# A hybrid SSM, attention and FFN kernel on eight cores: some steps stand elsewhere in the order tables of its two roles

## The chip, the cores and the metric

The kernel runs as one program on the 8 cores of one Trainium2 chip. Nothing is exchanged between the cores. The metric is the time on the device, in microseconds, of the slowest core. An execution is also profiled: for it the trace gives the span of each core (first to last instruction) and the clock that TensorE was granted.

## The reference

Input x has shape 4 x 1024 x 128. Four blocks with residuals follow each other, each on a layer norm of x:

```python
x = x + mamba(_layernorm(x), ...)      # L0_attn_a: conv, selective scan over T = 1024, gate, W_out
x = x + ffn(_layernorm(x), ...)        # L0_ffn
x = x + attn(_layernorm(x), ...)       # L0_attn_b: mixes the batch only within the first 16 positions
x = x + ffn(_layernorm(x), ...)        # the same weights again

def mamba(x):
    x_b, z = split(x @ W_in)                       # 2 x 256 channels
    xc = silu(conv_b + causal_conv4(x_b, conv_w))
    delta_raw, B, C = split(xc @ W_xproj)          # 8 + 16 + 16
    delta = softplus(delta_raw @ W_dt + b_dt)
    h_t = exp(delta * A) * h_{t-1} + delta * B * xc    # 256 channels x 16 states
    return ((h . C) + D * xc) * silu(z) @ W_out

def ffn(x):
    h = silu(x @ w1.T * s1) * (x @ w2.T * s2)      # 128 -> 512, ternary weights
    h = gelu(h @ h1.T * sh1)                       # 512 -> 512
    h = gelu(h @ h2.T * sh2)                       # 512 -> 512
    return h @ w3.T * s3                           # 512 -> 128
```

The attention block uses, of each sequence, only its first 16 positions; the other positions get just the output bias `ob`.

## The kernel before

**Tiling.** Channels lie on the 128 partitions (the 256 inner channels in two tiles), time runs along the free dimension. Two cores share one of the four sequences. The even core has the first 512 positions, the odd core the last 512. An even core is in the role `FIRST`, an odd one in the role `SECOND`.

**Even cores** split their half again into two parts of 256 positions: `A` (with front `M`: norm, convolution, projections) and `B` (front `N`). Beside them they carry a small piece `S` (the 4 x 16 first positions of all sequences, which the attention needs) through the scan and the first FFN, and then the attention `T`. The 16 states are done in eight pairs. Of pair `p` of half `A` there are: `A.B{p}` and `A.C{p}` on TensorE (a row of B or C spread over the partitions, by a product with a column of `pick`), `A.cc{p}` on ScalarE (copy of C to `cs`), `A.dec{p}` on ScalarE (decays), `A.u{p}` and `A.scan{p}` on VectorE, `A.g{p}` on GpSimd (times C) and `A.sum{p}` on TensorE (adds the pair to y). Half `B` has the same.

**Odd cores** have to know the state at the end of the first 512 positions. Piece `P` computes it: `P.E{n}` on ScalarE (L753), `P.V{n}` mostly on GpSimd (L575), `P.acc{n}` on VectorE (L1024). Their own 512 positions are scanned whole (`X.u`, `X.scan`, `X.sum`), and the last state in two halves (`A.scanh`, `B.scanh`, `B.gh`, `B.sum`). From `A.out` on both roles run the FFNs of two parts of 256 positions.

**FFN steps** of piece q: `gp`/`vp` (first products), `si`, `mu`, `hi`/`lo` (the rounded value and its remainder), `h` (product with h1, 16 matmuls for tiles 0 and 1), `gt`/`ge` (gelus), `hh`, `gg`, `dn`, `fres`. `S.h0` is the first product with h1 of the small piece.

**Weights.** The FFN weights arrive in four parts in the memory that the scans use later. `C.wh{k}` casts part k to the rounded type, `C.wl{k}` makes its remainder, `C.rest{k}` adds up its size. The first scan waits for all four remainders. `C.count` and `C.known` find out whether remainders are zero, and TensorE then takes the exact branch of the FFN products.

**The order.** Each engine runs its steps in the order of a table: the strings `FIRST[engine]` and `SECOND[engine]`. Waits on semaphores stand in the steps and are computed from the tables. So a table only sets the order on its engine. `C.warm{n}` is n % 10 products of 128 columns whose result nobody reads; from 100 on they are placed late in the program (`LATER`).

**Near and far.** The code of an odd core lies in two places: the first `NEAR[engine]` steps ahead of the code for the even cores, the rest behind it. Between them an engine makes a far jump:

```python
NEAR = {"pe": 27, "act": 24, "dve": 28, "pool": 10}
def near_part(engine):
    return SECOND[engine].split()[:NEAR[engine]]
def far_part(engine):
    return SECOND[engine].split()[NEAR[engine]:]
```

**Waits that matter here** (in the units of the engines): `A.scan0` waits for `C.wl0` to `C.wl3`, `A.dec0` and `A.u0`; `S.ss` waits for `S.cut`, which follows `S.exps`; `h.B{p}` waits for `h.cc{p-1}` and `h.C{p}` for `h.scan{p-1}`; `S.gt`/`S.ge` wait for `S.h`; `P.re{d}` waits for `P.ab{d}`; `P.B{p}` (p < 2) for `P.ab{p}` and `P.re{p}`; `P.dl` for `P.sl` and both `P.re`; `M.dl` for `M.sl`; `M.bdr` for `M.xp`; `B.sum` for `B.gh`; the late warm products for the last two `P.acc`.

Of the kernel before, what the change touches and what calls it, by code (L numbers as in the profile page):

```python
# [39 lines left out]
def offsets(parts):  # L40
# [19 lines left out]
    "pe": """  # L60
C.warm6 S.cent C.taps S.var C.warm1 S.px1 S.px0 S.pz1 M.cent S.pz0 S.xp M.var S.dt1 S.dt0 S.B M.px1 M.px0 M.pz1 C.warm4 M.pz0
C.warm2 M.xp C.warm6 M.dt1 M.dt0 C.warm1 C.warm4 N.px1 S.C N.px0 N.pz1 N.xp A.B0 A.C0 S.sum A.B1 N.pz0 A.C1 A.B2 S.out A.C2 A.B3
A.C3 A.sum0 A.B4 S.fm0 N.dt1 N.dt0 A.C4 S.fv0 A.sum1 A.B5 A.C5 C.warm107 C.count A.B6 A.sum2 S.gp1 S.vp0 S.gp0 A.C6 S.vp1 A.sum3
A.B7 A.C7 A.sum4 B.B0 C.warm104 B.C0 A.sum5 B.B1 S.gp3 S.gp2 A.sum6 B.C1 S.vp3 A.sum7 S.vp2 B.B2 B.C2 S.h0 B.B3 C.warm102 B.C3
A.out B.B4 B.sum0 S.h2 S.h3 B.C4 B.B5 B.sum1 B.C5 S.hh0 B.sum2 B.B6 B.sum3 B.C6 S.hh3 S.hh2 A.fm0 B.B7 S.dn0 A.fv0 T.co B.sum4
T.vo B.C7 B.sum5 T.ci B.sum6 T.vi B.sum7 A.gp1 A.vp1 T.k T.v A.vp0 T.q A.gp0 T.kk T.vv A.gp3 A.vp3 A.vp2 A.gp2 T.ck B.out T.vk
B.fm0 T.vit B.fv0 T.qq0 T.rep T.cq0 T.vq0 B.vp1 B.gp0 B.vp0 B.gp1 T.logit0 A.h0 B.vp3 B.gp2 T.pt0 B.gp3 B.vp2 T.att0 A.h2 T.qq1
A.h3 T.cq1 T.vq1 B.h0 T.logit1 B.h2 B.h3 A.hh0 B.hh0 B.hh3 T.pt1 B.hh2 T.att1 A.hh2 T.qq2 A.hh3 T.cq2 B.dn0 T.vq2 B.fm1 T.logit2
B.fv1 A.dn0 T.pt2 B.gp5 T.diff B.vp5 B.gp4 B.vp4 T.att2 B.vp7 T.ow B.gp7 B.vp6 B.gp6 A.fm1 A.fv1 B.h4 B.h7 B.h6 A.gp5 A.vp4
A.vp5 A.gp4 B.hh4 B.hh7 A.vp7 A.gp7 A.gp6 A.vp6 B.hh6 A.h4 A.h7 A.h6 B.dn1 A.hh4 A.hh6 A.hh7 A.dn1  # L70
""",
# [37 lines left out]
C.warm103 B.sum A.sum C.count B.out A.out B.fm0 A.fm0 B.fv0 A.fv0 B.vp0 B.gp0 B.gp1 B.vp1 A.gp1 A.vp1 A.gp0 A.vp0 B.vp2 B.vp3
B.gp3 B.gp2 A.vp3 A.gp3 A.gp2 A.vp2 B.h0 B.h3 B.h2 A.h0 B.hh0 A.h3 A.h2 B.hh2 B.hh3 A.hh0 B.dn0 A.hh3 A.hh2 B.fm1 A.dn0 B.fv1  # L110
A.fm1 A.fv1 B.vp5 B.gp5 B.gp4 B.vp4 A.vp5 B.gp7 B.vp7 A.gp5 B.vp6 B.gp6 A.vp4 A.gp4 A.vp7 A.gp7 A.vp6 A.gp6 B.h4 B.h7 B.h6 A.h4
A.h7 A.h6 B.hh4 A.hh4 B.hh7 A.hh7 B.hh6 A.hh6 B.dn1 A.dn1
# [1858 lines left out]
```

How the kernel before makes its waits and increments, by code:

```python
        def by_role(e, k, common, first, near, second):  # L446
            e.wait_ge(role_in, 16)
            is_first = e.to_reg(e.value_load(role_sb[0:1, 0:1]))
            common()
            e.br_eq(is_first, 0, on_true=f"near_{k}", on_false=f"__if_{k}_true")
            with nc.body(f"near_{k}", valid_engines=[e.engine]):
                e.sem_inc(arrived, 1)
                near()
                e.br(f"__if_{k}_false")
            for half, program in (("true", first), ("false", second)):
                with nc.body(f"__if_{k}_{half}", valid_engines=[e.engine]):
                    if program is first:
                        e.sem_inc(arrived, 1)
                    program()
                    e.br(f"role_{k}_end")
            nc.switch_bb(f"role_{k}_end")
# [3 lines left out]
        @block.sync  # L466
        def _(sp):
            sp.dma_start(role_sb[:, :], role).then_inc(role_in, 16)
            sp.dma_start(x_extra[:, :], extra).then_inc(extra_in, 16)
            sp.dma_start(w_in[:, :], w_x).then_inc(wx_in, 16)
            sp.wait_ge(ident_in, 16)
            sp.wait_ge(cols_in, 16)
            sp.dma_start(x_own[:, :], own).then_inc(own_in, 16)
            sp.dma_start(M[:, P:FRONT_MATS], mats[:, P:FRONT_MATS]).then_inc(mats_in, 16)
            sp.wait_ge(arrived, 4)
            for k in range(WPARTS):
                sp.dma_start(staged[:, k * WPART:(k + 1) * WPART], fmats[:, k * WPART:(k + 1) * WPART]).then_inc(w_in_parts[k], 16)
```

## Time and profile before

| | us |
|---|---|
| median of 3 runs (lowest to highest) | 197.64 (196.93 to 199.48) |
| the profiled execution | 197.44 |
| its longest span (core 5) | 195.6 |
| spans of all cores | 189.2 to 195.6 |
| on core 5: TensorE busy | 144.9 (74%) |
| VectorE busy | 138.1 (71%) |
| ScalarE busy | 110.8 (57%) |
| GpSimd busy | 88.6 (45%) |

Spans and busy times come from one profiled execution. The busy share of an engine is an average over stages with different limits: up to about 128 us the scans run, behind them the FFNs. TensorE's busy time is that of pipelined matmuls. DMA is used up to about 22 us for inputs and weights and at the end for the result.

### The profile page before, as it was taken

Reading aid. Unit: us, or ns where it says so; the run is one execution under the profiler, and the core shown is the slowest. Engines: PE = TensorE matmul, PEld = TensorE weight load, DVE = VectorE, ACT = ScalarE, POOL = GpSimd, SP = SyncE. Lnnn points to the kernel's source line nnn. Section 1 sums busy time; section 2 is a strip of 40 time slices with the busy share of each in tenths; the row PEclk is TensorE's granted clock in tenths of the full one; section 3 lists DMA queues with packets and bytes.
Section 4 is the critical chain, followed back from the end, with each engine's and each line's share of the span. In section 5 each row is a group of like instructions: output and inputs, shape, how many; then the busy total and the mean of one; then the engine's idle time right before and its main releaser. Section 6 shows DMA issues by size and latency. Waiting matters only on the chain. (4 is left out here: it accounts for less than half of the span.)

```text
span 195.6 us, 2036 instructions; the slowest of 8 cores (189.2 to 195.6 us)
## 1 busy us (share of the span) xinstructions
PE 144.9 (74%) x564; PEld 88.9 (45%) x564; DVE 138.1 (71%) x243; ACT 110.8 (57%) x195; POOL 88.6 (45%) x50
## 2 busy tenths in 40 slices
...
GB/s 106 175 277 304 92 0 0 7 7 0 0 0 2 0 0 0 2 0 0 3 0 0 0 0 0 0 0 0 2 5 0 0 3 0 0 0 3 0 4 57
DMA packets 1973, 5.13 MB, mean 26 GB/s; under 512 B 227, under 2 KB 867, under 8 KB 1956
## 3 DMA queue, kind: packets, MB, share of 16 engines
...
q8 instruction: 8, 0.13, 0.3%
...
## 5 line engine op out<-in xcount | busy, mean ns | idle before, releaser
L590 POOL TENSOR_TENSOR U<-U,cs 128x1024 f32<-128x1024 f32 x15 | 37.0, 2475 | 9.7 <-DVE U L1088 8.6
L1406 PE MATMUL PS<-U,M 128*128 128x512 f32 x64 | 39.4, 761 | 2.7 <-POOL U L590 1.7
L575 POOL TENSOR_TENSOR EP<-EP,one_role 128x1024 f32<-128x1024 f32 x14 | 33.0, 2369 | 13.6 <-ACT EP L753 13.5
L1088 DVE TENSOR_TENSOR_SCAN U<-A,state,PS 128x512 f32<-128x512 f32 x30 | 36.5, 1262 | 0.4
L1406 PE MATMUL PS<-front_rounded,pick 96*128 96x512 f32 x32 | 15.3, 568 | 14.1 <-DVE U L1088 13.8
L787 ACT ACTIVATE A<-front,a_neg 128x512 f32<-128x512 f32 x32 | 21.1, 712 | 6.0 <-DVE U L1088 6.0
L1406 PE MATMUL PS<-fb,WH 128*128 128x256 f32 x160 | 21.8, 288 | 3.5 <-DVE fb L1181 2.4
L1406 PEld LDWEIGHTS PS<-U,M 128*128 128x128 f32 x64 | 15.6, 246 | 18.7 <-issue 13.2
L1406 PE MATMUL PS<-one_role_rounded,pick 96*128 96x512 f32 x16 | 10.5, 667 | 17.7 <-DVE EP L1024 17.7
L1406 PE MATMUL PS<-fa,WH 128*128 128x256 f32 x160 | 22.3, 288 | 1.2 <-DVE fa_t L1187 1.0
L1406 PEld LDWEIGHTS PS<-fb,WH 128*128 128x128 f32 x160 | 20.3, 195 | 4.7 <-DVE fb L1181 3.2
L753 ACT ACTIVATE EP<-one_role,a_neg 128x512 f32<-128x512 f32 x32 | 20.8, 711 | 2.5 <-issue 1.4
L1406 PEld LDWEIGHTS PS<-fa,WH 128*128 128x128 f32 x160 | 20.5, 196 | 1.8 <-DVE fa_t L1187 1.3
L1072 DVE TENSOR_TENSOR PS<-front,PS 128x1024 f32<-128x1024 f32 x16 | 19.3, 1220 | 2.2 <-PE PS L1406 1.1
L1024 DVE SCALAR_TENSOR_TENSOR EP<-EP,PS 128x512 f32<-128x512 f32 x32 | 20.3, 677 | 0.1
L794 ACT ACTIVATE cs<-PS 128x512 f32<-128x512 f32 x16 | 9.3, 590 | 18.7 <-PE PS L1406 18.6
L1406 PEld LDWEIGHTS PS<-front_rounded,pick 96*128 96x128 f32 x32 | 6.6, 229 | 23.5 <-issue 22.2
L1406 PEld LDWEIGHTS PS<-one_role_rounded,pick 96*128 96x128 f32 x16 | 4.0, 253 | 27.2 <-DVE EP L1024 26.1
L1216 DVE SCALAR_TENSOR_TENSOR EP<-PS,C,EP 128x256 f32<-128x256 f32 x4 | 1.9, 484 | 16.4 <-PE PS L1406 16.4
L1406 PE MATMUL PS<-front,M 128*128 128x256 f32 (+3 forms) x20 | 10.9, 668 | 1.8 <-DVE front L1146 1.0
L665 ACT ACT_TABLE_LOAD x8 | 10.3, 1283 | 2.9 <-DMA role_sb<-role 2.8
L559 POOL TENSOR_TENSOR WL<-U,WH 128x1280 fp32r<-128x1280 f32 x4 | 11.5, 2910 | 0.1
...
## 6 DMA issues: line engine op xcount, KB each, us to landing
...
```

The lines of the kernel that those rows point to most:

```text
L559: ended(pool.tensor_tensor(WL[:, k * WPART:(k + 1) * WPART], staged[:, k * WPART:(k + 1) * WPART], WH[:, k * WPART:(k + 1) * WPART].bitcas ...
L575: ended(pool.tensor_tensor(EP[:, n % NE, :, :], EP[:, n % NE, :, :], FP.dx[:, :, :], ALU.mult), "P")
L590: ended(pool.tensor_tensor(u, u, cs[:, n % 2, :].unsqueeze(1).broadcast_to([P, DT, H]), ALU.mult), "X")
L665: act.preload_act_table_set({"ln": "natural_log_exp_and_others", "silu": "silu_and_others", "gelu": "gelu_and_others"}[name])
L753: ended(act.activation(EP[:, n % NE, d, :], later[:, d, :], ACT.Exp, scale=a_neg[:, d, n:n + 1]), "P")
L787: ended(act.activation(A[:, n % NA, d, :], FO.dl[:, d, :], ACT.Exp, scale=a_neg[:, d, n:n + 1]), "X")
L794: ended(act.activation(cs[:, n % 2, :], bank(own_c_bank(n)), ACT.Copy), "X")
L1024: ended(dve.scalar_tensor_tensor(e, e, 1.0, bank(PREFIX_BANKS[n % 2]), ALU.mult, ALU.mult, accum_out=state[:, n, d:d + 1]), "P")
L1072: ended(dve.tensor_tensor(inputs(n), FO.dx[:, :, :], bank(own_b_bank(n)).unsqueeze(1).broadcast_to([P, DT, H]), ALU.mult), "X")
L1088: ended(dve.tensor_tensor_scan(U[:, n % NU, d, :], A[:, n % NA, d, :], inputs(n)[:, d, :], before(n, d), ALU.mult, ALU.add), "X")
L1216: last = dve.scalar_tensor_tensor(dst[:, lo:], F.inner[0][:, lo:], col("s3"), src[:, lo:], ALU.mult, ALU.add)
L1406: return te.matmul(out, w, x, start=start, stop=stop, **kw)
```

## The change

Only the order tables and one number of `NEAR` change.

- Even cores, weights: `C.wh3` on VectorE stands right behind `S.su1` (it stood behind `M.dx`, ahead of `N.bhi`), and `C.wl3` on GpSimd ahead of `S.cut` (it stood behind it).
- Even cores, TensorE: `A.B5` ahead of `A.sum1`; `B.B3` ahead of `S.h0`; the two products of `C.warm102` are left out.
- Odd cores, VectorE: `NEAR["dve"]` is 23, so that the far jump stands between `P.blo` and `P.re0` (it stood between `M.blo` and `P.dl`); `P.bdr` stands behind `M.ch4`.
- Odd cores, ScalarE: `M.re0` ahead of `P.sl`.
- Odd cores, TensorE: `C.warm103` ahead of `B.sum` becomes `C.warm106`; `C.warm103` comes behind `C.count` and `C.warm104` behind `A.fv0`.

```diff
 FIRST["pe"]
-... A.C4 S.fv0 A.sum1 A.B5 A.C5 C.warm107 C.count ...
+... A.C4 S.fv0 A.B5 A.sum1 A.C5 C.warm107 C.count ...
-... B.B2 B.C2 S.h0 B.B3 C.warm102 B.C3 A.out B.B4 ...
+... B.B2 B.C2 B.B3 S.h0 B.C3 A.out B.B4 ...
 SECOND["pe"]
-C.warm103 B.sum A.sum C.count B.out A.out B.fm0 A.fm0 B.fv0 A.fv0 B.vp0 ...
+C.warm106 B.sum A.sum C.count C.warm103 B.out A.out B.fm0 A.fm0 B.fv0 A.fv0 C.warm104 B.vp0 ...
 SECOND["act"]
-... P.ab1 P.se P.sl M.re0 M.ab0 ...
+... P.ab1 P.se M.re0 P.sl M.ab0 ...
-NEAR = {"pe": 27, "act": 24, "dve": 28, "pool": 10}
+NEAR = {"pe": 27, "act": 24, "dve": 23, "pool": 10}
```

VectorE of the even cores, around `S.su1` (the last row of `EP<-one_role,PS` shown first) and behind `M.dx`:

```order
 L1128 TENSOR_TENSOR EP<-one_role,PS 128x1024
+L926 CAST WH<-U 128x1280
 L986 COPY front<-PS 8x256
 L976 CAST front_rounded<-PS 96x256
@@ -53,5 +50,4 @@
 L1141 TENSOR_TENSOR EP<-EP,PS 128x1024 x2
 L1003 TENSOR_TENSOR front<-front 128x512
-L926 CAST WH<-U 128x1280
 L976 CAST front_rounded<-PS 96x256
```

The cast C.wh3 moved from behind `M.dx` (L1003) to ahead of `M.bdr` (L986).

TensorE of the even cores, around `S.h0` (the row of 16 with `WH`); the rows with `pick` are B.B and B.C steps, the one with `mean_w` is C.warm102, `front,M` is A.out:

```order
-L1406 MATMUL PS<-front_rounded,pick 128x256 x4
+L1406 MATMUL PS<-front_rounded,pick 128x256 x6
 L1406 MATMUL PS<-one_role_rounded,WH 128x64 x16
-L1406 MATMUL PS<-front_rounded,pick 128x256 x2
-L1406 MATMUL PS<-mean_w 128x128 x2
 L1406 MATMUL PS<-front_rounded,pick 128x256 x2
 L1406 MATMUL PS<-front,M 128x256 x2
```

B.B3 moved ahead of S.h0 (six matmuls with `pick` there instead of four), and the two warm products are gone.

VectorE of the odd cores, the end of its near part and the start of its far part (P.bdr is L986 on `one_role`, P.re is L991, M.bdr, M.bhi and M.blo are the last three rows of the far part shown):

```order
 L976 CAST one_role_rounded<-PS 96x512
 L981 TENSOR_TENSOR one_role_rounded<-PS,one_role_rounded 32x512
-L991 TENSOR_SCALAR one_role<-PS,C 128x512 x2
-L986 COPY front<-PS 8x512
-L976 CAST front_rounded<-PS 96x512
-L981 TENSOR_TENSOR front_rounded<-PS,front_rounded 32x512
 L455 UNCONDITIONAL_BRANCH
```

The five rows from P.re0 on left the near part; they stand at the start of the far part now, ahead of P.dl (L998).

## Rows read from the trace of the kernel before

**Rows 1.** Cores: span and mean granted TensorE clock of four of the eight

```profile
core 0: 193.4 us, clock 0.894
...
core 3: 194.1 us, clock 0.850
...
core 5: 195.6 us, clock 0.843
core 6: 194.3 us, clock 0.912
```

**Rows 2.** Chain that ended last, core 6, 87 to 111 us: start, length, engine

```profile
88.43 9.52 PE PS L1406 x42
...
98.72 11.41 PE PS L1406 x54
```

**Rows 3.** Timeline of core 0, VectorE: start, length, instruction, idle before it

```profile
28.71 0.43 DVE L986 COPY front<-PS 8x256 f32<-8x256 f32 x1 [2.90 <-PE PS L1406]
...
43.13 1.26 DVE L1057 TENSOR_TENSOR_SCAN U<-A,PS 128x256 f32<-128x256 f32 x2 [1.42 <-ACT A L767]
```

**Rows 4.** Timeline of core 0, GpSimd: C.wl2 and C.wl3

```profile
24.76 2.91 POOL L559 TENSOR_TENSOR WL<-U,WH 128x1280 fp32r<-128x1280 f32 x1 [3.56 <-DVE WH L926]
...
40.08 2.92 POOL L559 TENSOR_TENSOR WL<-U,WH 128x1280 fp32r<-128x1280 f32 x1 [8.85 <-DVE WH L926]
```

**Rows 5.** Timeline of core 6, a cast on VectorE beside GpSimd

```profile
115.54 1.30 DVE L1174 CAST fa<-EP 128x256 fp32r<-128x256 f32 x1
...
114.34 2.35 POOL L583 TENSOR_TENSOR U<-U,cs 128x1024 f32<-128x1024 f32 x1 [0.71 <-DVE U L1057]
```

**Rows 6.** Timeline of core 0, TensorE: A.B2

```profile
48.98 0.77 PE L1406 MATMUL PS<-front_rounded,pick 96*128 96x256 f32 x2 [2.81 <-ACT cs L777]
```

**Rows 7.** Timeline of core 0, VectorE: A.u5

```profile
64.28 1.29 DVE L1038 TENSOR_TENSOR PS<-front,PS 128x512 f32<-128x512 f32 x2 [1.86 <-PE PS L1406]
```

**Rows 8.** Timeline of core 6, TensorE: S.h0 in two pieces, B.B3, C.warm102, B.C3

```profile
85.96 1.08 PE L1406 MATMUL PS<-one_role_rounded,WH 128*128 128x64 f32 x8
88.43 1.36 PE L1406 MATMUL PS<-one_role_rounded,WH 128*128 128x64 f32 x8 [1.40 <-DVE one_role_rounded L1197]
89.61 0.77 PE L1406 MATMUL PS<-front_rounded,pick 96*128 96x256 f32 x2
90.18 1.06 PE L1406 MATMUL PS<-mean_w 128*128 128x128 f32 x4
91.11 0.77 PE L1406 MATMUL PS<-front_rounded,pick 96*128 96x256 f32 x2
```

**Rows 9.** Timeline of core 6, ScalarE: B.cc2 and a gelu of S.h3

```profile
88.86 0.57 ACT L777 ACTIVATE cs<-PS 128x512 f32<-128x512 f32 x1
...
97.65 0.31 ACT L832 ACTIVATE one_role_rounded<-PS,C 128x64 fp32r<-128x64 f32 x1 [0.50 <-PE PS L1406]
```

**Rows 10.** Timeline of core 0, TensorE: second piece of S.h0

```profile
88.32 1.91 PE L1406 MATMUL PS<-one_role_rounded,WH 128*128 128x64 f32 x8 [1.39 <-DVE one_role_rounded L1197]
```

**Rows 11.** Windows of core 0: stretch, length, TensorE busy, granted clock, DMA

```profile
88.00:92.00 4.00, 3.46 (x15) 0.50 0.00 0
```

**Rows 12.** Timelines of cores 0 and 6, VectorE: B.u6 on either

```profile
104.08 1.29 DVE L1038 TENSOR_TENSOR PS<-front,PS 128x512 f32<-128x512 f32 x2
...
105.73 1.29 DVE L1038 TENSOR_TENSOR PS<-front,PS 128x512 f32<-128x512 f32 x2 [1.68 <-PE PS L1406]
```

**Rows 13.** Timeline of core 5, VectorE: P.dl behind the far jump

```profile
37.08 1.23 DVE L998 TENSOR_TENSOR one_role<-one_role 128x1024 f32<-128x1024 f32 x1 [2.22 <-issue]
```

**Rows 14.** Timeline of core 5, ScalarE: P.E0 behind its far jump

```profile
42.97 1.33 ACT L753 ACTIVATE EP<-one_role,a_neg 128x512 f32<-128x512 f32 x2 [1.37 <-issue]
```

**Rows 15.** Timeline of core 3, TensorE: C.warm103, then B.sum and A.sum

```profile
126.48 0.83 PE L1406 MATMUL PS<-mean_w 128*128 128x128 f32 x6
127.32 1.98 PE L1406 MATMUL PS<-U,M 128*128 128x512 f32 x4
```

**Rows 16.** Windows of core 5: stretch, length, TensorE busy, granted clock, DMA

```profile
138.00:142.00 4.00, 4.00 (x23) 0.57 0.01 2
```

More of the change, by code:

```diff
@@ L62 @@
 C.warm2 M.xp C.warm6 M.dt1 M.dt0 C.warm1 C.warm4 N.px1 S.C N.px0 N.pz1 N.xp A.B0 A.C0 S.sum A.B1 N.pz0 A.C1 A.B2 S.out A.C2 A.B3
[L63 to L70, printed above, removed]
+A.C3 A.sum0 A.B4 S.fm0 N.dt1 N.dt0 A.C4 S.fv0 A.B5 A.sum1 A.C5 C.warm107 C.count A.B6 A.sum2 S.gp1 S.vp0 S.gp0 A.C6 S.vp1 A.sum3
+A.B7 A.C7 A.sum4 B.B0 C.warm104 B.C0 A.sum5 B.B1 S.gp3 S.gp2 A.sum6 B.C1 S.vp3 A.sum7 S.vp2 B.B2 B.C2 B.B3 S.h0 B.C3 A.out B.B4
+B.sum0 S.h2 S.h3 B.C4 B.B5 B.sum1 B.C5 S.hh0 B.sum2 B.B6 B.sum3 B.C6 S.hh3 S.hh2 A.fm0 B.B7 S.dn0 A.fv0 T.co B.sum4 T.vo B.C7
+B.sum5 T.ci B.sum6 T.vi B.sum7 A.gp1 A.vp1 T.k T.v A.vp0 T.q A.gp0 T.kk T.vv A.gp3 A.vp3 A.vp2 A.gp2 T.ck B.out T.vk B.fm0 T.vit
+B.fv0 T.qq0 T.rep T.cq0 T.vq0 B.vp1 B.gp0 B.vp0 B.gp1 T.logit0 A.h0 B.vp3 B.gp2 T.pt0 B.gp3 B.vp2 T.att0 A.h2 T.qq1 A.h3 T.cq1
+T.vq1 B.h0 T.logit1 B.h2 B.h3 A.hh0 B.hh0 B.hh3 T.pt1 B.hh2 T.att1 A.hh2 T.qq2 A.hh3 T.cq2 B.dn0 T.vq2 B.fm1 T.logit2 B.fv1
+A.dn0 T.pt2 B.gp5 T.diff B.vp5 B.gp4 B.vp4 T.att2 B.vp7 T.ow B.gp7 B.vp6 B.gp6 A.fm1 A.fv1 B.h4 B.h7 B.h6 A.gp5 A.vp4 A.vp5
+A.gp4 B.hh4 B.hh7 A.vp7 A.gp7 A.gp6 A.vp6 B.hh6 A.h4 A.h7 A.h6 B.dn1 A.hh4 A.hh6 A.hh7 A.dn1
 """,
@@ L84 @@
     "dve": """
-C.pick C.aneg C.conv S.norm C.wh0 C.wl0 S.bhi S.bdr S.blo C.wh1 M.norm S.re1 S.re0 S.dl S.dx S.sd0 S.sd1 C.wh2 S.su1 M.bdr M.bhi
-M.blo S.su0 S.ss0 S.ss1 M.dl S.sg1 S.sg0 M.dx C.wh3 N.bhi A.u0 A.scan0 S.y1 A.u1 A.keep0 S.y0 A.scan1 S.yz A.keep1 A.u2 N.blo
+C.pick C.aneg C.conv S.norm C.wh0 C.wl0 S.bhi S.bdr S.blo C.wh1 M.norm S.re1 S.re0 S.dl S.dx S.sd0 S.sd1 C.wh2 S.su1 C.wh3 M.bdr
+M.bhi M.blo S.su0 S.ss0 S.ss1 M.dl S.sg1 S.sg0 M.dx N.bhi A.u0 A.scan0 S.y1 A.u1 A.keep0 S.y0 A.scan1 S.yz A.keep1 A.u2 N.blo
 A.scan2 C.some S.res A.keep2 A.u3 N.bdr A.scan3 A.u4 A.keep3 A.scan4 S.fn0 A.u5 A.keep4 S.fh0 A.scan5 S.fx0 C.known A.u6 N.dl
```

14 lines of the change are left out of this document (7 added, 7 removed).

## The prediction

> **What bounds the kernel now.** The kernel's time is that of its slowest core, so I read the spans by core first [rows 1]. In the profiled execution core 5 (odd) ends last with 195.6 us, core 6 (even) needs 194.3, core 3 (odd) 194.1 and core 0 (even) 193.4. Four cores of both roles lie within 2.2 us, so no edit to one role alone can move the kernel by more than about 1.3 us: the other role then ends last. The execution took 197.44 us, 1.84 us more than the longest span, and lies 0.20 us under the median of the three runs (197.64). I sum in spans, add 1.84 to get an execution, and 0.20 to get to the median.
>
> Next comes the chain of waits of an even core [rows 2]. From 88.43 us it is TensorE for 9.52 us without a break, then one copy on ScalarE, then TensorE for 11.41 us more. So between 88 and 110 us an even core is held by TensorE's order of work, and this is where the change edits that order. Before that stretch VectorE is busy nearly all the time, so its timeline is what to read there.
>
> For the odd cores I read the timelines of VectorE and ScalarE around the far jump, and TensorE's at the end of the scans.
>
> **Even cores: the last weight part.** Its cast C.wh3 leaves 39.2 us and goes into a pause in which VectorE waits 2.90 us for the projection of M, until 28.71 us [rows 3]. Its remainder C.wl3 on GpSimd ran from 40.08 to 43.00 us [rows 4], and the first scan, which waits for all remainders, began at 43.13 [rows 3]. The row names ScalarE as the releaser, but the end of C.wl3 fits to 0.13 us. With C.wl3 gone from there the first scan needs only its inputs and its decays, both ready at 41.7 us, so it should start near 41.8: 1.3 us sooner.
>
> Is the pause really free? In it GpSimd runs C.wl2, from 24.76 to 27.67 us [rows 4]. A cast of 256 columns took 1.30 us on core 6 and ended at 116.84, while a GpSimd multiply ran from 114.34 to 116.69 [rows 5]. It was held until that one had ended. So I let C.wh3 end at 27.67 + 0.83 = 28.5 us, still before 28.71. C.wl3 then runs 28.6 to 31.5 us, and the memset S.cut behind it ends at about 31.9 instead of 31.2. The small scans S.ss wait for it, some 0.6 us; they have slack, since the work behind them waits until 40 us for N's projection. The Trainium skill, "SBUF — State Buffer", section "Who interferes with whom", says that a two-port cast and a GpSimd instruction exclude each other for a whole instruction. By that rule the pause holds only what is left of it behind C.wl2, about 1.0 us; the rows above say the same, and the sum is unchanged.
>
> Where do the 1.3 us go? The third pair of decay inputs A.u2 needs A.B2 on TensorE, which waits for the copy A.cc1: it starts at 48.98 us after 2.81 us of waiting for ScalarE [rows 6]. ScalarE is busy without a gap there and its order is not changed, so A.B2 stays where it is and A.u2 with it (49.8 us). The bounds are 0 and 1.3 us; I take **0**, since that wait is measured.
>
> **Even cores: A.B5 ahead of A.sum1.** On core 0 VectorE waits 1.86 us for A.B5 [rows 7]; on core 6 it does not wait there. A.B5 needs A.cc4, so on core 0 it can come about 1.6 us sooner. But A.sum1 then lies behind it, and the count of inexact weights and A.B6, for which VectorE waits next, come later by the same work. I take 0, with bounds of -1.6 us on core 0 and +0.3 us.
>
> **Even cores: B.B3 ahead of S.h0, and C.warm102 left out.** This is the term that matters. Before, the first eight matmuls of S.h0 run at 85.96, the other eight at 88.43 as soon as their operands exist; B.B3 follows at 89.61, two warm products at 90.18, B.C3 at 91.11 [rows 8]. B.B3 needs the copy B.cc2, which ScalarE ends at 88.86 + 0.57 = 89.43 [rows 9]. Now TensorE waits for that copy first, idle from 86 us on, with S.h0 queued behind. Then: B.B3 at 89.53, 0.57 us; S.h0 with all 16 matmuls, 2 x 1.18 = 2.36 us at the pace of rows 8 (from 88.43 to 89.61); B.C3 at 92.46. The warm products' 0.93 us are saved and already counted. That is 1.35 us later than 91.11. The bounds: eight matmuls took 1.08 us in their quick row [rows 8] and 1.91 us on core 0 [rows 10], where the granted clock of that stretch was 0.50, that is 1.2 GHz [rows 11]. With them B.C3 lies at +0.9 or +2.8 us.
>
> Who pays? VectorE does not need B.B3 early (it takes it up at 91.5 us), but ScalarE's gelus of S.h0 wait for the product, and the copies B.cc3 and B.cc4 stand behind them. ScalarE had 0.50 us to spare at the last gelu [rows 9], less than the shift. So B.B5 and what follows on the critical chain move by about 1.3 us on core 6, where VectorE already waits 1.68 us for the result [rows 12]. On core 0 it starts the same product at 104.08 without a wait, with some 0.5 us in hand [rows 12]; but there S.h0 ran at the low clock, and at a pace between its own and that of core 6 the shift of B.C3 is 1.7 to 3.1 us, 2.4 in the middle.
>
> How TensorE's clock falls afterwards cannot be derived: the same stretch from B.B5 to B.B6 took some 1.7 us longer on core 6 than on core 0. Half of that may come back on core 6. So **core 6: 194.3 + 1.3 - 0.8 = 194.8**, **core 0: 193.4 + 2.4 - 0.5 = 195.3**.
>
> **Odd cores: far jump sooner.** The jump of VectorE costs 2.22 us on core 5 between M.blo and P.dl, with nothing to wait for [rows 13]. It now stands behind P.blo, where VectorE waits 0.5 and 1.1 us for P.ab0 and P.ab1 anyway. P.re0 and P.re1 then end about when M's projection comes, up to 0.1 us late. P.dl could begin about 2.2 us sooner, but P.sl on ScalarE is moved behind M.re0, which waits for TensorE; that leaves some 0.6 us. Even these reach no one: M.dl waits for M.sl, which ends at 41.6 us in both kernels, 0.13 us before M.dl ran. And ScalarE's first P.E0 waits 1.37 us for its own far jump [rows 14], which is not moved; GpSimd multiplies its result from 44.4 us and VectorE's first accumulation reads that. Bounds: 0.1 us lost, 0.5 us gained on most odd cores; I take a loss of **0.1** for core 5.
>
> **Odd cores: warm products.** C.warm106 does six ahead of B.sum where three stood. On core 3 three took 0.83 us and B.sum followed at once [rows 15], so three more cost **0.8 us** there. On core 5 TensorE had a pause of that length before B.sum, so they are free. The seven others (C.warm103, C.warm104) fill pauses of 1.0 and 1.5 us. Their return: on core 5 the granted clock was 0.57 from 138 to 142 us [rows 16]; the other odd cores show no such fall. Products at half speed for about 3 us lose some 1.3 us. I assume that the filled pauses prevent this. So core 5: 195.6 + 0.1 - 1.3 = 194.4, core 3: 194.1 + 0.8 - 0.3 = 194.6.
>
> **Sum.** Spans of 195.3 (core 0), 194.8 (6), 194.6 (3), 194.4 (5): the slowest 195.3, the execution 197.1, at the median's level 197.3. I forecast **197.4 us**: what the odd cores gain, the even cores give back.
>
> **Rivals.** *Gain on both sides.* TensorE keeps the full clock through S.h0. Then 16 matmuls take 2.16 us, core 0 rises by 0.7 to 194.1, and core 3 with 194.7 ends last: 196.7 us. With a warm product on core 3 that costs nothing, or the early first scan carried through, 196.2. For it: the eight matmuls before the pause on core 6 ran in 1.08 us [rows 8]. Against it: the pause ahead of S.h0 grows from 1.40 us to over 3 us. *Slower.* The long pause drops the clock for S.h0 and for the sums behind it. S.h0 then takes 3.82 us and the sums 1.7 us more; core 0 comes to 193.4 + 2.6 + 1.7 = 197.7, the kernel to 199.7 us. It decides once S.h0 needs more than about 2.6 us on core 0. For it: core 0 fell to 0.50 after a pause of only 1.39 us [rows 10, 11]. The Trainium skill's "TensorE: Matmul & The Clock Gate", section "What's actually happening", makes this a rule: an idle TensorE is throttled and activity releases it. By that rule the removal of C.warm102 and the pause ahead of S.h0 speak against the change; the row of core 0 agrees. *The change doesn't do what it says.* The jump costs more than the two waits hold, and M's projection is taken up late: each us beyond goes straight into odd cores, 1 us more gives 198 us.
>
> **Numbers.** Forecast 0.50, gain 0.25, slower 0.20, jump 0.05. The range reaches from the gain's 196.2 to the slower case's 199.7. A change of under 2%, 4 us, can't be told from none in this kernel, and no case reaches it alone; faster by over 2% 0.03, within 2% 0.92, slower by over 2% 0.05 (two half-clock stretches more, beside the slower case).
>
> **What would show it.** Even cores: first scan near 41.8 us, A.u2 still at 49.8; B.B3 at about 89.5 with S.h0 behind it, B.C3 past 92, and a longer wait of VectorE before the seventh product of B (105.7 us now). Odd cores: the 2.2 us gap gone from before P.dl, the first accumulation unmoved at 46.8; clock 1.00 from 138 to 142 us. I am wrong if S.h0 ends before 91.5 us, if A.u2 moves, or if the first accumulation comes a us sooner.

## The result, and the profile after

| | before | after |
|---|---|---|
| median of 4 runs | 197.88 us (196.93 to 199.48) | 200.50 us (199.90 to 206.43) |
| profiled execution | 197.44 us | 200.52 us |
| slowest core in it | core 5 (odd), 195.6 | core 0 (even), 198.7 |
| even cores' spans | 193.4, 193.9, 191.0, 194.3 | 198.7, 195.8, 198.5, 198.6 |
| odd cores' spans | 191.9, 194.1, 195.6, 189.2 | 188.4, 192.9, 193.9, 190.0 |

The changed kernel is slower: ratio 1.0155, 95% interval 1.0099 to 1.0212, about 3 us. Forecast were 197.4 us and at most 199.7. Executions over 1.5% longer than their kernel's fastest, or with one die over 1% longer at a lower clock, are left out of every ratio and mean here, so a ratio need not equal the quotient of two medians.

The odd cores got slightly shorter, all even cores longer. VectorE's timeline tells where: the products A.u0 to B.u7 (line 1038) stand in the same order in both kernels, so the distance from one to another can be compared core by core. Times are us, worked out from the starts of those rows; the clock is that of one window per core.

| core | A.u0 starts | A.u0 to A.u4 | A.u4 to A.u7 | A.u7 to B.u3 | B.u3 to B.u6 | clock, 84 to 106 us | span |
|---|---|---|---|---|---|---|---|
| before 0 | 40.43 | 18.06 | 14.15 | 18.71 | 12.73 | 0.84 | 193.4 |
| before 2 | 40.98 | 18.07 | 13.55 | 18.71 | 14.21 | 0.77 | 193.9 |
| before 4 | 40.99 | 17.91 | 12.31 | 18.71 | 12.73 | 0.84 | 191.0 |
| before 6 | 41.13 | 18.07 | 13.55 | 18.71 | 14.27 | 0.77 | 194.3 |
| after 0 | 42.81 | 18.07 | 13.78 | 18.71 | 16.80 | 0.72 | 198.7 |
| after 2 | 40.34 | 17.91 | 13.85 | 18.72 | 16.82 | 0.69 | 195.8 |
| after 4 | 41.25 | 18.08 | 13.97 | 18.71 | 18.09 | 0.62 | 198.5 |
| after 6 | 42.82 | 18.09 | 13.76 | 18.71 | 16.80 | 0.72 | 198.6 |

In the mean of the four cores: start +0.92, A.u0 to A.u4 0.00, A.u4 to A.u7 +0.45, B.u3 to B.u6 **+3.64**, the rest to the end -0.28. Together +4.7 us, which is the difference of the mean spans (193.15 and 197.90). Three quarters lie in the one stretch that holds B.B3 and S.h0.

The start is not the change's. It is later by 2.4 and 1.7 us on cores 0 and 6, on core 4 by 0.3 us, and sooner on core 2. e1 below has none of the edits that stand ahead of A.u0, and starts at 42.84 and 42.89 us on the same two cores. The spread begins at 6.8 us, in four products of the taps, in code that no edit touches. TensorE on core 6, before and then after:

```profile
6.83 2.12 PE L1406 MATMUL PS<-WC,one_col 1*128 1x512 f32 x4
```

```profile
6.83 3.78 PE L1406 MATMUL PS<-WC,one_col 1*128 1x512 f32 x4
```

In the profiles of all these kernels A.u0 starts anywhere from 38.7 to 45.6 us.

**The stretch that lost.** TensorE on core 6 of the changed kernel, answering to [rows 8]: B.C2, B.B3, S.h0 in one piece, B.C3, and the first sums.

```profile
87.47 0.47 PE L1406 MATMUL PS<-front_rounded,pick 96*128 96x256 f32 x2 [1.31 <-DVE U L1057]
91.51 0.76 PE L1406 MATMUL PS<-front_rounded,pick 96*128 96x256 f32 x2 [3.57 <-ACT cs L777]
92.07 3.46 PE L1406 MATMUL PS<-one_role_rounded,WH 128*128 128x64 f32 x16
95.34 0.78 PE L1406 MATMUL PS<-front_rounded,pick 96*128 96x256 f32 x2
95.91 1.91 PE L1406 MATMUL PS<-front,M 128*128 128x256 f32 x4
```

The granted clock of core 6 in the stretch (start and end, length, busy time and count of each engine, granted clock, DMA share, GB/s):

```profile
84.00:90.00 6.00, 2.63 (x10) 1.30 (x9) 5.91 (x15) 5.94 (x12) 5.28 (x3) 1.00 0.00 1
90.00:101.00 11.00, 9.49 (x36) 8.13 (x37) 10.21 (x21) 8.04 (x16) 6.09 (x3) 0.53 0.01 1
101.00:106.00 5.00, 4.22 (x19) 2.59 (x18) 3.99 (x6) 4.47 (x11) 2.50 (x2) 0.81 0.00 0
```

B.B3 waits 3.57 us for the copy B.cc2. From 90 to 101 us the mean clock is 0.53, and on core 4 it is 0.50, that is 1.2 GHz. S.h0 takes 3.46 us. Who waits for it is on ScalarE: the first gelu, then the copies behind the gelus.

```profile
90.79 0.58 ACT L777 ACTIVATE cs<-PS 128x512 f32<-128x512 f32 x1
91.38 1.28 ACT L665 ACT_TABLE_LOAD   x1
95.56 0.32 ACT L838 ACTIVATE one_role<-PS,C 128x64 f32<-128x64 f32 x1 [2.90 <-PE PS L1406]
...
102.44 0.60 ACT L777 ACTIVATE cs<-PS 128x512 f32<-128x512 f32 x1
```

VectorE, the same core: B.u4, then the remainders S.ll3 and S.ll2, queued ahead of B.u5, and B.u5 and B.u6.

```profile
98.28 1.29 DVE L1038 TENSOR_TENSOR PS<-front,PS 128x512 f32<-128x512 f32 x2 [0.61 <-PE PS L1406]
...
103.34 2.34 DVE L1203 TENSOR_TENSOR one_role_rounded<-one_role,one_role_rounded 128x64 fp32r<-128x64 f32 x2 [1.01 <-ACT one_role L838]
105.60 1.28 DVE L1038 TENSOR_TENSOR PS<-front,PS 128x512 f32<-128x512 f32 x2
...
110.18 1.29 DVE L1038 TENSOR_TENSOR PS<-front,PS 128x512 f32<-128x512 f32 x2 [0.40 <-PE PS L1406]
```

The chain that ended last on core 6 runs through the same two stretches of TensorE as in [rows 2], later by 3.1 and 4.5 us:

```profile
91.51 10.90 PE PS L1406 x46
102.44 0.61 ACT cs L777
103.18 11.38 PE PS L1406 x54
```

### The profile page after: what moved, and what is told of

Same layout as the page of the kernel before. It is cut to its first block, busy times and chain, and to the rows that moved or that the text cites. A ratio compares the mean times of both kernels' runs of the same rounds, so it can differ in the third digit from the quotient of the medians.

```text
span 198.7 us, 2907 instructions; the slowest of 8 cores (188.4 to 198.7 us)
## 1 busy us (share of the span) xinstructions
PE 166.5 (84%) x939; PEld 132.9 (67%) x939; DVE 140.0 (70%) x303; ACT 143.0 (72%) x278; POOL 65.8 (33%) x49
## 4 chain that ended last, share of the span: by engine, by line
PE 37%; ACT 11%; DVE 7%; issue 3%; DVEq 0%; ACTq 0%
PE PS L1406 37%; ACT L665 4%; ACT A L767 1%; DVE U L1057 1%; ACT EP L825 1%; ACT fa_t L825 1%; DVE PS L1038 1%; ACT cs L777 1%; DVE EP L1216 0%; ACT one_role L856 0%; ACT EP L812 0%; DVE EP L1187 0%; ACT EP L818 0%; DVE one_role L1316 0%; DVE EP L1169 0%
## 5 line engine op out<-in xcount | busy, mean ns | idle before, releaser
L1406 PE MATMUL PS<-front_rounded,pick 96*128 96x256 f32 x64 | 21.0, 418 | 16.4 <-ACT cs L777 11.4
L1406 PEld LDWEIGHTS PS<-front_rounded,pick 96*128 96x128 f32 x64 | 12.7, 230 | 25.1 <-issue 24.7
L1406 PE MATMUL PS<-U,M 128*128 128x512 f32 x48 | 27.8, 693 | 0.0
L767 ACT ACTIVATE A<-front,a_neg 128x256 f32<-128x256 f32 x64 | 26.8, 498 | 0.1
L1038 DVE TENSOR_TENSOR PS<-front,PS 128x512 f32<-128x512 f32 x32 | 20.7, 691 | 3.0 <-PE PS L1406 2.9
L1057 DVE TENSOR_TENSOR_SCAN U<-A,carried,PS 128x256 f32<-128x256 f32 x32 | 21.3, 727 | 0.4
L1057 DVE TENSOR_TENSOR_SCAN U<-A,PS 128x256 f32<-128x256 f32 x32 | 19.3, 667 | 0.2
L1406 PEld LDWEIGHTS PS<-one_role_rounded,WH 128*128 128x128 f32 x80 | 12.7, 238 | 2.0 <-issue 1.9
L1406 PE MATMUL PS<-one_role_rounded,WH 128*128 128x64 f32 x80 | 13.7, 324 | 0.0
L1406 PE MATMUL PS<-mean_w 128*128 128x128 f32 x70 | 10.8, 307 | 0.0
L1406 PEld LDWEIGHTS PS<-mean_w 128*128 128x128 f32 x70 | 10.2, 220 | 0.5 <-issue 0.3
```

Of the source, the lines that this page charges most:

```text
L767: ended(act.activation(A2[:, (MIX[h].before + p) % NA, d, s, :], FRONT[FRONT_OF[h]].dl[:, d, :], ACT.Exp, scale=a_neg[:, d, n:n + 1]), h)
L1038: ended(dve.tensor_tensor(to, dx[:, d, :].unsqueeze(1).broadcast_to([P, 2, N2]), b, ALU.mult), h)
L1057: ended(dve.tensor_tensor_scan(U2[:, g % NU, d, s, :], A2[:, g % NA, d, s, :], inputs[:, s, :], before, ALU.mult, ALU.add), h)
L1406: return te.matmul(out, w, x, start=start, stop=stop, **kw)
```

## The experiments

Each was timed beside the kernel before. A ratio is to that kernel, with its 95% interval. "Even" and "odd" are the mean spans of those cores over the n executions that count. Pooled over 73 executions the kernel before has 193.7 (even) and 192.4 (odd); an even core was the slowest in 57 of the 73 (in 4 more an even and an odd core are equal).

| run | ratio | n | even | odd | slowest even |
|---|---|---|---|---|---|
| changed kernel | 1.0155 (1.0099 to 1.0212) | 3 | 197.8 | 192.6 | 198.5 |
| e1 B.B3 order, no C.warm102 | 1.0156 (1.0097 to 1.0215) | 4 | 197.6 | 191.9 | 198.6 |
| e2 A.B5 | 1.0023 (0.9989 to 1.0056) | 11 | 194.7 | 192.2 | 195.7 |
| e3 cast | 0.9989 (0.9943 to 1.0035) | 9 | 193.1 | 192.3 | 195.1 |
| e4 odd cores | 0.9977 (0.9942 to 1.0012) | 11 | 193.6 | 191.5 | 195.0 |
| e5 e1 + 9 warm | 1.0001 (0.9955 to 1.0047) | 7 | 193.8 | 191.9 | 195.6 |
| e6 no C.warm102 alone | 1.0001 (0.9968 to 1.0034) | 9 | 194.6 | 191.7 | 195.5 |
| e7 B.B3 order alone | 1.0137 (1.0084 to 1.0191) | 4 | 197.6 | 192.2 | 198.5 |
| e8 e1 + S.ll late | 1.0170 (1.0127 to 1.0213) | 5 | 196.4 | 192.1 | 198.6 |
| e9 changed + 9 warm | 1.0172 (1.0094 to 1.0249) | 5 | 197.5 | 192.0 | 199.7 |
| e10 e1 + 3 warm | 1.0194 (1.0114 to 1.0273) | 4 | 197.5 | 193.4 | 199.5 |
| e11 far jump alone | 1.0011 (0.9969 to 1.0053) | 8 | 194.0 | 192.9 | 195.9 |
| e12 warm in before's pauses, odd cores | 0.9978 (0.9942 to 1.0015) | 9 | 194.4 | 192.6 | 195.8 |
| e13 e9 without A.B5's move | 1.0190 (1.0114 to 1.0265) | 3 | 195.1 | 191.7 | 198.0 |
| e14 e5 + A.B5's move | 1.0249 (1.0176 to 1.0323) | 3 | 197.5 | 192.1 | 199.7 |
| e15 cast, odd cores, A.cc1 sooner | 1.0006 (0.9969 to 1.0043) | 10 | 193.4 | 191.5 | 195.2 |
| e16 cast, odd cores | 0.9963 (0.9914 to 1.0012) | 8 | 192.6 | 191.7 | 194.4 |
| e17 e16 + e1 + 13 warm | 1.0203 (1.0103 to 1.0304) | 4 | 194.6 | 191.3 | 197.9 |
| e18 e17 + 5 warm ahead of B.C2 | 1.0057 (0.9964 to 1.0151) | 3 | 193.9 | 191.1 | 195.1 |

### Which edit holds the loss: e1 to e4

One edit each on the kernel before. e1:

```diff
-S.vp2 B.B2 B.C2 S.h0 B.B3 C.warm102 B.C3
+S.vp2 B.B2 B.C2 B.B3 S.h0 B.C3
```

> The kernel before with one edit: on even cores B.B3 stands ahead of S.h0 and C.warm102 is left out. My reading of the two traces: this edit is the loss. It should show the 16.8 us from B.u3 to B.u6 of the changed kernel (12.7 to 14.3 before), S.h0 in one group of some 3.5 us, and 2.5 to 4 us more on every even core, so 199.5 to 200.5 us. Rival A: the order is nearly free (my recorded 1.3 us on core 6) and the loss is the front of the program, 1.7 us later on cores 0 and 6, together with A.B5: then 197.5 to 198.5 us and 14 to 15 us from B.u3 to B.u6.

e2:

```diff
-S.fv0 A.sum1 A.B5 A.C5
+S.fv0 A.B5 A.sum1 A.C5
```

> The kernel before with one edit: on even cores A.B5 stands ahead of A.sum1. From A.u4 to A.u7 the changed kernel needed 13.8 to 14.0 us on all even cores, the kernel before 12.3, 13.6, 13.6 and 14.2. So I expect 13.8 to 14.0 on all of them, a mean loss of 0.4 us on even cores, and a time within 0.5 us of before, as the slowest even core gains nothing or little. Rival: the wait of C.known, 1.1 us, comes on top on every even core, and the time rises by 1 us or more.

e3 moves C.wh3 (VectorE) and C.wl3 (GpSimd) as the change does:

> The kernel before with one edit: on even cores C.wh3 and C.wl3 in the pause of M's projection. Expected as recorded: the first scan 1.3 us sooner behind A.u0, A.u2 then waits 1.3 us, 18.1 us from A.u0 to A.u4 as before, and the time unchanged within 0.4 us. Rival: the cast held behind C.wl2 pushes M's part and S.ss, A.u0 comes 0.5 us or more later on every even core, and the time rises by that.

e4 takes over the odd cores' orders and the value 23 of NEAR:

> The kernel before with the edits of the odd cores alone (far jump behind P.blo, P.sl behind M.re0, warm products). In the changed kernel the odd cores ended at 188.4 to 193.9 us, where before had 189.2 to 195.6. If that is the edits' doing, odd spans fall by some 1.7 us in the mean, the even cores set the time with about 194, and the kernel takes 196.0 to 197.0. Rival: the odd spans differ by the clock's luck in one execution only; the means over the runs stay within 0.5 us and the time stays at 197.9.

e1 alone has the whole loss: ratio 1.0156, mean even span 197.6 against 197.8 of the changed kernel, B.u3 to B.u6 of 17.5, 17.1, 18.3 and 16.0 us. Rival A (the front and A.B5) is out. Core 4 of e1, TensorE, is the worst form of it: the pause, S.h0, and later the sixteen products of S.h2 and S.h3 at the low clock too.

```profile
90.27 0.77 PE L1406 MATMUL PS<-front_rounded,pick 96*128 96x256 f32 x2 [3.56 <-ACT cs L777]
90.83 3.46 PE L1406 MATMUL PS<-one_role_rounded,WH 128*128 128x64 f32 x16
...
97.73 4.24 PE L1406 MATMUL PS<-one_role_rounded,WH 128*128 128x64 f32 x16
```

e3 came out as recorded. e4's odd cores fell by 0.7 us (192.24 to 191.50, beside its own runs of before), less than half of the 1.7 us expected. The kernel fell by 0.2%, within its interval, since even cores set its time. Even the 0.7 us are hardly clear of noise: in e6, where no odd core is edited, the odd cores are 0.6 us below their own runs of before (191.71 and 192.30). e2 moved the time by less than its interval, but the mean even span by 1.0 us, more than expected: A.u4 to A.u7 took 15.95, 13.87, 13.91 and 14.75 us.

### Clock, warm products or queue: e5 to e8 and e10

e5 adds to e1:

```diff
-B.B2 B.C2 B.B3 S.h0 B.C3
+B.B2 B.C2 C.warm109 B.B3 S.h0 B.C3
```

> The order of the run with B.B3 ahead of S.h0, and nine warm products (C.warm109) in the pause ahead of B.B3. Theory 1, the clock: the pause lets TensorE fall to 1.2 GHz and S.h0 takes 3.46 us for it, with the sums behind. Filled, S.h0 takes 2.2 us, ScalarE waits 1.6 instead of 2.9 us for it, and the time falls by 1 to 2 us against that run, to 198.5 to 199.5 us. Theory 2, the order: S.h0's sixteen products behind B.B3 are late at either clock, and GpSimd holds S.ll; the time stays above 200 us.

e10 is the same with C.warm103, three products:

> B.B3 ahead of S.h0, and three warm products in the pause in place of nine: a pause of some 2.9 us is left. If every part of the pause counts, S.h0 runs at the low clock on most even cores and the time is 199.5 to 200.5 us. If a single touch were enough, it is 198 us as with nine.

e6 leaves C.warm102 out of the kernel before:

> The kernel before without C.warm102, its order otherwise kept. If the missing warm products are the loss, the even cores rise by 1 us or more and the time passes 198.5 us. If the order is the loss, B.C3 comes 0.9 us sooner on even cores and the time is 197.0 to 198.0 us.

e7 moves B.B3 ahead of S.h0 and keeps C.warm102:

> B.B3 ahead of S.h0, with C.warm102 kept behind S.h0. The two warm products stand behind S.h0 at the low clock and delay B.C3 by 0.9 us, so 200.4 to 201.5 us if nothing else changes. If it was the missing warm products that cost the kernel its time, it comes back to 198 us.

e8 adds to e1, on VectorE:

```diff
-B.u4 B.scan4 S.ll3 S.ll2 B.u5 A.res
+B.u4 B.scan4 B.u5 S.ll3 S.ll2 A.res
```

> The order of the run with B.B3 ahead of S.h0, and on VectorE S.ll3 and S.ll2 behind B.u5 instead of ahead of it. In the changed kernel VectorE waited 1.01 to 2.41 us there for ScalarE and the two instructions took 2.34 us beside a GpSimd multiply, 0.34 us elsewhere. If this queueing carries a part of the loss, B.u5 comes some 2 us sooner, the wait ahead of B.u6 grows from 0.3 to 1 us or more, and the time falls by 1 to 1.5 us, to 199.0 to 199.7 us. If TensorE alone sets it (B.B5 late), B.u6 stays and so does the time, 200.4 us.

The order is dear without filling and nearly free with it. e7 keeps C.warm102 and still loses 1.4%, so the loss is not the missing C.warm102. e6 leaves the time where it was, but it is not free: its mean even span is 1.0 us above its own runs of before (194.55 and 193.53), and B.u3 to B.u6 took 15.88 and 15.86 us on cores 0 and 6, at a mean clock of 0.61. e5 has a ratio of 1.0001; its median over all executions, 198.37 against 197.57 us beside it, leaves room for a small loss. Its core 6, TensorE, B.C2 to B.C3:

```profile
83.91 0.47 PE L1406 MATMUL PS<-front_rounded,pick 96*128 96x256 f32 x2 [1.31 <-DVE U L1057]
84.22 2.17 PE L1406 MATMUL PS<-mean_w 128*128 128x128 f32 x18
87.94 0.47 PE L1406 MATMUL PS<-front_rounded,pick 96*128 96x256 f32 x2 [1.55 <-ACT cs L777]
88.25 1.87 PE L1406 MATMUL PS<-one_role_rounded,WH 128*128 128x64 f32 x16
89.95 0.48 PE L1406 MATMUL PS<-front_rounded,pick 96*128 96x256 f32 x2
```

and its clock:

```profile
90.00:101.00 11.00, 8.60 (x54) 6.56 (x54) 10.82 (x21) 10.76 (x23) 8.50 (x5) 1.00 0.01 1
```

The sixteen products take 1.87 us at 2.4 GHz where the changed kernel needs 3.46, with B.B3 in the same place. B.u3 to B.u6 is 12.72 and 12.73 us on cores 0 and 6, which end at 190.6 and 191.0 us; on core 4 the clock still fell (0.77 from 84 to 106 us) and it took 16.64. B.B3 and S.h0 of core 4:

```profile
90.56 0.47 PE L1406 MATMUL PS<-front_rounded,pick 96*128 96x256 f32 x2 [2.51 <-ACT cs L777]
90.87 2.93 PE L1406 MATMUL PS<-one_role_rounded,WH 128*128 128x64 f32 x16
```

The wait that the nine products leave ahead of B.B3 tells the cores apart. In e5 and the two filled kernels e9 and e13 below it is 1.54 to 1.56 us on eight profiled even cores: S.h0 takes 1.87 us on all eight, and B.u3 to B.u6 12.7 to 14.3 us. On the other four it is 2.50 to 2.52 us: S.h0 takes 2.15 to 2.93 us, and B.u3 to B.u6 15.3 to 17.9 us. Why it is a us longer on some cores no run here shows; the unfilled e1 has the same two kinds, with 3.56 and 4.54 us.

Three products, e10, leave a wait of 2.88 or 2.89 us; on all four cores S.h0 takes 3.42 or 3.46 us. B.u3 to B.u6 is 15.76 to 15.90 us, against 16.0 to 18.3 us in e1, but the time does not come back (1.0194).

e8 answers the question of the queue. S.ll took 0.49 us instead of 2.34, but B.u5 then waited 3.04 us for TensorE and B.u6 1.78:

```profile
101.77 1.29 DVE L1038 TENSOR_TENSOR PS<-front,PS 128x512 f32<-128x512 f32 x2 [3.04 <-PE PS L1406]
102.97 0.49 DVE L1203 TENSOR_TENSOR one_role_rounded<-one_role,one_role_rounded 128x64 fp32r<-128x64 f32 x2
...
108.15 1.29 DVE L1038 TENSOR_TENSOR PS<-front,PS 128x512 f32<-128x512 f32 x2 [1.78 <-PE PS L1406]
```

The time stayed (1.0170), and so did the slowest even core (198.6); B.u3 to B.u6 took 18.4, 18.3, 14.7 and 18.4 us. The mean even span was 1.2 us less than in e1, so some cores may gain, but on the cores that set the time the wait and the hold at S.ll only stand in for a wait for TensorE.

### What undoes the filling in the changed kernel: e9, e13, e14

e9 puts C.warm109 into the changed kernel ahead of B.B3:

> The changed kernel with one addition: nine warm products (C.warm109) in the pause ahead of B.B3 on even cores. If the pause's low clock is the whole loss of the change, this kernel comes back to the level of before or, with the odd cores' edits, slightly under it: 196.5 to 198.0 us, B.u3 to B.u6 at 12.7 us on some even cores and 14 to 16 on the others. If the edits act together in another way (A.B5, the cast), it stays at 199 us or more.

e13 also puts A.B5 back behind A.sum1; e14 is e5 with A.B5 moved:

> The changed kernel with C.warm109 ahead of B.B3 and A.B5 back behind A.sum1. The warm products took the loss back in the kernel before (198.4 against 197.6 us) but not in the changed kernel (201.8). If A.B5's place is what keeps it there, this one comes back to 197 to 198.5 us. If it is the cast or the odd cores, it stays above 200 us.

> The kernel before with B.B3 ahead of S.h0, C.warm109 ahead of it, C.warm102 out, and A.B5 ahead of A.sum1. If A.B5's place undoes what the warm products give back, 200.5 to 202 us, with a mean even span of 197 or more (193.8 without A.B5's move). If A.B5 is not it, 198 us as without.

e9 did not come back (1.0172): a miss of my theory.

With A.B5 moved the mean even span is 197.5 in both filled kernels (e9, e14), without it 193.8 and 195.1 (e5, e13). Between e5 and e14, which differ by A.B5's place alone, the move costs 3.7 us of mean even span and 2.5% of the time. Between e9 and e13 the mean differs by 2.5 us, but e13 has three executions that differ by up to 3.7 us, and the time does not differ (1.0172 and 1.0190).

The profiles of e9 and e13 have mean even spans of 196.6 and 193.8 us. Of these 2.9 us, 1.4 lie ahead of A.u0, where the edit cannot be the cause. The A part has 1.1: A.u4 to A.u7 took 13.86, 13.79, 14.60 and 13.79 us in e9, and 13.55, 12.31, 13.55 and 12.31 in e13. B.u3 to B.u6 has 1.2, twenty us behind the edit: 14.27, 17.85, 14.28 and 14.27 against 15.32, 12.72, 15.28 and 12.72. The rest to the end gives 0.8 back. The mean clock from 84 to 106 us differs too (0.84, 0.69, 0.84, 0.84 in e9 and 0.92, 1.00, 0.92, 1.00 in e13), but a higher mean clock does not always go with a shorter stretch: e13's cores 0 and 4 have 0.92 and 15.3 us, e9's have 0.84 and 14.3 us. S.h0 took 1.87 us on three cores of e9 and on two of e13, so it is not through a slower S.h0 that e9's stretch is longer. Whether and how the move reaches it no run here shows.

Why the move costs in the A part is in the rows. TensorE and VectorE of core 6, first before:

```profile
60.22 1.94 PE L1406 MATMUL PS<-U,M 128*128 128x512 f32 x4
...
63.16 0.47 PE L1406 MATMUL PS<-front_rounded,pick 96*128 96x256 f32 x2 [0.73 <-DVE U L1057]
...
67.02 0.14 DVE L940 TENSOR_SCALAR w_split<-PS 128x1 int32<-128x1 f32 x1
```

then after:

```profile
63.67 0.77 PE L1406 MATMUL PS<-front_rounded,pick 96*128 96x256 f32 x2 [1.57 <-ACT cs L777]
64.24 3.05 PE L1406 MATMUL PS<-U,M 128*128 128x512 f32 x4
...
69.91 0.16 DVE L940 TENSOR_SCALAR w_split<-PS 128x1 int32<-128x1 f32 x1 [1.10 <-PE PS L1406]
```

Before, A.sum1 filled TensorE's wait for A.cc4. Now A.B5 waits 1.57 us for it, the sums behind it take 3.05 us instead of 1.94, and C.known, which VectorE has ahead of A.u6, waits 1.10 us for the count. On the twelve profiled even cores of the changed kernel, e2 and e9 (with the move) A.u4 to A.u7 is never under 13.76 us; of the twenty of before, e1, e5, e13 and e16 (without it) seven took 12.30 to 12.32 us.

A.B5 does not explain all of it. e13, without the move, stays at 1.0190 where e5 is at 1.0001; its slowest even core was at 198.0 us in the mean of three executions. What e13 has and e5 has not are the cast and the odd cores' edits. e17 below has these too, filled and with A.B5 in its old place, and does not come back either. So the cast and the odd cores' edits stand as a rival for a part of what undoes the filling. No run puts one of them alone on e5.

### Odd cores, and better versions: e11, e12, e15 to e18

> The kernel before with the far jump behind P.blo and P.sl behind M.re0 on odd cores, without their warm products. All odd edits together took 0.7 us off the mean odd span (192.24 to 191.50). By my recorded working the jump gives -0.1 to +0.5 us and the warm products the rest; so the mean odd span stays at 192.0 to 192.4, and the time, which even cores set, at that of before. If the jump carries the gain, the odd cores' first scan comes 0.5 us or more sooner and the odd mean is 191.5.

e12 takes the odd cores' edits and adds, in before's order on the even cores, C.warm105 ahead of B.C2 and another ahead of S.h0:

> The kernel before with the odd cores' edits, and on even cores five warm products ahead of B.C2 and five ahead of S.h0, in pauses of 1.31 and 1.40 us that the kernel before has. If the clock of even cores falls at 89 us because of these pauses, more of them stay at 2.4 GHz through the sums, end near 191 us as the luckiest did, and the kernel takes 195.5 to 196.3 us. If the fall has been set earlier, or the products push S.h0, it stays at 196.7 us or above.

e15 is the cast and the odd edits, and on ScalarE:

```diff
-A.dec2 C.rest3 N.sz0 A.cc1 A.dec3 A.cc2 A.cc3
+A.dec2 A.cc1 C.rest3 N.sz0 A.cc2 A.dec3 A.cc3
```

> The kernel before with the cast in the pause and the odd cores' edits, and on ScalarE A.cc1 ahead of C.rest3 and A.cc2 ahead of A.dec3. The cast frees the first scan 1.3 us sooner and A.u2 loses it to a wait of 1.3 us for A.B2, which stands behind A.cc1. With A.cc1 some 2.9 us sooner that wait goes: A.u0 to A.u4 takes 16.8 to 17.2 us instead of 18.1, and the kernel 195.3 to 196.5 us. Rival: A.B5 comes no sooner, the wait ahead of A.u5 to A.u7 grows by the same, and the time is 196.8.

> The kernel before with the cast in the pause and the odd cores' edits, nothing else. Each was within 0.3% of before. Both together: 196.4 to 197.8 us. It tells what of the run with A.cc1 is A.cc1's doing.

e17 joins e16, B.B3's order and C.warm109 C.warm104 in the pause; e18 adds C.warm105 ahead of B.C2:

> B.B3 ahead of S.h0 with the pause filled to thirteen warm products (C.warm109, C.warm104), the cast in the pause, the odd cores' edits, A.B5 where it was. With nine products two of four profiled even cores kept 2.4 GHz from 84 to 106 us and ended at 190.6 and 191.0 us. If the pause of 1.5 to 2.5 us that nine left decides on the others, thirteen keep most even cores there, and the time is 194.5 to 196.0 us. If the clock falls for what lies elsewhere, it stays at 197 to 200 us as with nine.

> The same with five more warm products ahead of B.C2, in the pause of 1.31 us that both kernels have there. If every pause counts, 0.5 us or more under the run with thirteen; if the clock of this stretch is set before 84 us, the same time as that run.

e11: the jump alone moves nothing (odd 192.9, its own runs of before 193.0), so the 0.7 us of e4, if they are real, point to the warm products; these were not run alone. e12 gives no more than e4. e15 did what was said at its place: A.u0 to A.u4 is 16.67 or 16.68 us instead of 18.06, so A.cc1 was what ate the cast's 1.3 us. A.u4 to A.u7 then took 0.45 us more in the mean than in e16 and the time did not follow (1.0006 to e16's 0.9963). Of the 1.4 us the profile keeps 0.9, and no measurement shows them. e17 missed and e18 is unclear. With thirteen products one profiled even core of e17 took 12.73 us from B.u3 to B.u6 and the others 14.25, 14.27 and 16.68; of e18 two took 12.72 and 12.73 us and the others 14.26 and 17.85. The medians over all executions are 200.54 us (e17) and 200.12 us (e18) against 197.71 us beside both, so e18's 1.0057, from three executions, is the kinder reading. Filling more of the pause didn't keep the clock on every core. In both kernels some even cores end near 191 us and others above 196, and the slowest of them sets the time.

No version is shown to beat the kernel before. The nearest is e16 (0.9963, interval 0.9914 to 1.0012).

## Why the prediction was wrong

1. **What bounds.** I took core 5 for the core to beat, from one execution. In 57 of 73 executions of the kernel before an even core is slowest. So the odd cores' gain was worth little, and a loss on the even cores counts from its first us. I had also written that no edit to one role alone can move the kernel by more than about 1.3 us. That holds for a gain only: a loss on one role goes into the time in full, and this one was 3 us. It did not change the sign of my sum, but the rival "gain on both sides" had too much weight. Nor is a change of under 2% lost in this kernel's noise, as I wrote: 1.55% was measured, and the interval excludes 1.
2. **The cast: right.** On core 0 the first scan came 1.37 us behind A.u0's start instead of 2.70. The cast was held until C.wl2 had ended (2.63 us for 0.82, from 28.18), and M.bdr behind it still waited 0.30 us for TensorE. A.u2 waited 1.30 us, and A.u0 to A.u4 was unchanged. e3 shows no change of the time and e15 the reason.
3. **A.B5: its zero was wrong.** The bounds were -1.6 and +0.3 us; A.u4 to A.u7 grew by 0.45 in the changed kernel and the mean even span by 1.0 in e2, whose time did not move (1.0023). I had written that the count and A.B6 come later, and priced it at nothing because I saw no pause there. The pause is new: it is A.B5's own wait.
4. **B.B3 ahead of S.h0: this step failed.** Three terms of it. S.h0 was set to 2.36 us, a pace of core 6; it took 3.46, so B.C3 came 2.31 us later behind B.C2 on core 6 (7.87 against 5.56) and not 1.35. That lay inside my bounds of 0.9 to 2.8, of which the lower was added up wrongly: twice 1.08 us behind B.B3 gives 1.15. The terms -0.8 and -0.5, a clock that would give something back, were the wrong sign: the mean clock from 84 to 106 us went from 0.77 to 0.84 down to 0.62 to 0.72. And core 0's +2.4 - 0.5 was too small, since before it ran its last sums of the stretch at the full clock (1.00 from 101 to 106 us); it lost 4.07 us from B.u3 to B.u6, core 4 5.36, cores 2 and 6 2.6 and 2.5.
5. **The rival that came nearest** was "slower" with 199.7 us: the long pause drops the clock for S.h0 and the sums. It deserved more than 0.20. The row that decided was the one on core 0 [rows 10, 11], where a pause of 1.39 us was already followed by half clock, and the new pause is 3.56 us there. Even that rival was 0.8 us short; it named no loss for core 4, which had been the fastest even core. The Trainium skill, "TensorE: Matmul & The Clock Gate", section "What's actually happening", says that an idle TensorE is throttled and that activity releases it. The traces agree as far as S.h0 goes: it takes 3.46 us behind the pause, and 1.87 us on three of the four even cores of e5, where the pause is filled.
6. **Odd cores: core 5 right in the profile, core 3 not.** Core 5: the gap of the jump now 2.32 us ahead of 29.88, P.dl at 36.56 (0.5 us sooner), M.dl at 41.72 behind a wait of 0.43 for M.sl, the first accumulation at 46.82, clock 1.00 from 138 to 142 us. Its span was 193.9 us (194.4 forecast). On core 3 the six warm products took 1.50 us, 0.67 more than three [rows 15], and I had its span rise to 194.6 us for them. But they began 1.07 us sooner than before, B.sum at 126.75 us came 0.57 sooner, and the span was 192.9 us. The 0.3 us that I took off for core 3 had no row behind them. All this is one execution, and it was worth nothing to the time, as an even core ended last.

```profile
29.88 1.41 DVE L991 TENSOR_SCALAR one_role<-PS,C 128x512 f32<-128x512 f32 x2 [2.32 <-issue]
...
36.56 1.23 DVE L998 TENSOR_TENSOR one_role<-one_role 128x1024 f32<-128x1024 f32 x1 [1.53 <-ACT one_role L742]
...
41.72 1.23 DVE L998 TENSOR_TENSOR front<-front 128x1024 f32<-128x1024 f32 x1 [0.43 <-ACT front L742]
```

Of my own marks, "wrong if S.h0 ends before 91.5 us" held on no core, and B.C3 started at 92.8 to 95.3 us on the four even cores, as "past 92" had it, but further than its term.

**What stays open.** What decides, in one kernel, whether an even core keeps 2.4 GHz from 84 to 106 us (e5: two cores of four) or loses it in spite of the filling: the wait left ahead of B.B3 goes with it for S.h0, not for the sums behind. Then whether and how A.B5's place reaches this stretch, and whether the cast or the odd cores' edits take part in undoing the filling. Also whether e16 is 0.4% faster.
